# Attention with queries stationary: another order of a step's work on TensorE, ScalarE and VectorE

**Trace summary.** The page is one execution under the profiler, slowest core; times in us unless marked ns, Lnnn a source line. Parts: engine busy times, 40 slices in busy tenths (PEclk is TensorE's granted clock), DMA queues, the critical chain, the costliest instruction groups (busy, mean ns, idle before and its releaser), DMA issues.

```text
span 3017.8 us, 40213 instructions
## 1 busy us (share of the span) xinstructions
PE 2881.9 (95%) x15900; PEld 2728.3 (90%) x15900; DVE 1342.5 (44%) x1683; ACT 1018.6 (34%) x1496; POOL 77.9 (3%) x86
## 2 busy tenths in 40 slices
PE   8999999999999999999788888899999999999998
PEld 7899889899999999899777777799899999999997
DVE  3322232444445444578677676744522222222225
ACT  4322332232233223344466666632321121221222
POOL 0000000000000001100000000001000000000001
PEclk9999999999999999999899999999999999999999
DMA  4232223111111112031111111102111111111122
GB/s 168 95 99 78 78 94 127 65 43 56 56 42 56 42 56 70 18 98 56 60 56 53 54 56 56 59 34 98 67 59 56 60 65 56 57 69 56 56 82 87
DMA packets 88106, 203.00 MB, mean 67 GB/s; under 512 B 9476, under 2 KB 64260, under 8 KB 73832
## 3 DMA queue, kind: packets, MB, share of 16 engines
q1 hardware_dynamic: 88040, 202.09, 19.9%
HBM read 171.86 MB, written 30.21 MB: 67 GB/s over the span
## 4 chain that ended last, share of the span: by engine, by line
PE 86%; ACT 5%; DVE 5%; issue 3%; DMA 0%; SPq 0%; POOL 0%; DVEq 0%; ACTq 0%; POOLq 0%
PE PS L116 15%; PE PS L117 15%; PE PS L118 15%; PE PS L1413 4%; PE PS L397 3%; PE PS L399 3%; PE PS L398 3%; PE PS L422 3%; PE PS L423 3%; PE PS L424 3%; PE PS L553 2%; PE PS L554 2%; PE PS L555 2%; PE PS L1423 2%; PE PS L490 1%
## 5 line engine op out<-in xcount | busy, mean ns | idle before, releaser
L116 PE MATMUL PS<-XH,WH 128*128 128x400 f32 x2176 | 753.3, 346 | 4.6 <-ACT G L681 3.8
L118 PE MATMUL PS<-XH,WL 128*128 128x400 f32 x2176 | 747.2, 343 | 0.0
L117 PE MATMUL PS<-XL,WH 128*128 128x400 f32 x2048 | 706.9, 345 | 0.0
L116 PEld LDWEIGHTS PS<-XH,WH 128*128 128x128 f32 x2176 | 409.9, 188 | 9.9 <-ACT G L681 7.1
L118 PEld LDWEIGHTS PS<-XH,WL 128*128 128x128 f32 x2176 | 408.4, 188 | 0.0
L117 PEld LDWEIGHTS PS<-XL,WH 128*128 128x128 f32 x2048 | 384.7, 188 | 0.0
L1657 DVE TENSOR_TENSOR WL<-RAW,WH 128x1024 fp32r<-128x1024 f32 x86 | 105.4, 1225 | 525.9 <-ACT WH L1651 525.9
L86 ACT ACTIVATE WH<-RAW 128x1024 fp32r<-128x1024 f32 x120 | 127.1, 1060 | 549.7 <-PE PS L118 366.2
L92 DVE TENSOR_TENSOR WL<-RAW,WH 128x1024 fp32r<-128x1024 f32 x120 | 146.8, 1224 | 318.5 <-ACT WH L86 317.3
L1651 ACT ACTIVATE WH<-RAW 128x1024 fp32r<-128x1024 f32 x86 | 91.3, 1061 | 536.9 <-PE PS L118 531.9
L397 PE MATMUL PS<-CH,KWH 128*128 128x338 f32 (+1 forms) x512 | 168.0, 328 | 13.1 <-DVE CL L373 13.1
(11 more groups left out here) (239 smaller groups left out, 5082.2 us busy)
## 6 DMA issues: line engine op xcount, KB each, us to landing
RAW<-weights_dram SPq DMA_DIRECT2D x111, 1024.0 KB, 4.8
a_KRAW<-keys_scratch SPq DMA_DIRECT2D x32, 411.0 KB, 3.1
a_VRAW<-values_scratch SPq DMA_DIRECT2D x32, 384.0 KB
R<-context_dram SPq DMA_DIRECT2D x8, 1352.0 KB, 6.5
R<-context_dram SPq DMA_DIRECT2D x7, 1536.0 KB, 7.2
values_scratch<-VS SPq DMA_DIRECT2D x40, 256.0 KB
keys_scratch<-KS SPq DMA_DIRECT2D x8, 768.0 KB, 6.0
keys_scratch<-KS SPq DMA_DIRECT2D x8, 676.0 KB, 5.4
```

Of the source, the lines that this page charges most:

```text
L116: pe.matmul(out, wh, xh[:, k, cols], start=(k == 0), stop=False)
L117: pe.matmul(out, wh, xl[:, k, cols], start=False, stop=False)
L118: mm = pe.matmul(out, wl, xh[:, k, cols], start=False, stop=(k == KT - 1))
```

**Old kernel.**

- time, median of 3 runs: 3019.11 us (3014.55 to 3020.76)
- the profiled execution's own time: 3019.54 us
- its span in the trace: 3017.8 us
- granted TensorE clock, mean of the span: 0.981
- TensorE matmul busy: 2881.9 us, 95%
- VectorE busy: 1342.5 us, 44%
- ScalarE busy: 1018.6 us, 34%
- attention stage in the trace: 1484 to 1970 us, about 486 us

**Task.**

```python
k_full = jnp.concatenate([k_ctx, k], axis=1)       # 722 + 100 keys
v_full = jnp.concatenate([v_ctx, v], axis=1)
k_full = jnp.repeat(k_full, rep, axis=2)           # rep = 4 query heads for each
v_full = jnp.repeat(v_full, rep, axis=2)
scores = jnp.einsum('blhd,bmhd->bhlm', q, k_full) * scale + mask
probs = jax.nn.softmax(scores, axis=-1)
out = jnp.einsum('bhlm,bmhd->blhd', probs, v_full)
```

**Modification.** It gives the three engines another order of the same work inside a step, and adds a wait on `e_lo` ahead of the turning of chunks 2, 3 and 4. No instruction that computes is added or taken away.

```diff
--- before.py
+++ after.py
@@ -1419,6 +1419,9 @@
                 if k == 0:
 
                     pe.wait_ge(exped, 16 * b + (4 * v + 4 + 2))
+                if k in (2, 3, 4):
+
+                    pe.wait_ge(e_lo, 28 * b + (KC * v + k + 1))
                 for j in range(GRP):
                     mm = pe.transpose(c.PS[0:rows[k], turn_bank(v, k), j * T:(j + 1) * T],
                                       E[:, slot(v, j), k * P:k * P + rows[k]], c.ID[0:T, 0:T])
@@ -1456,19 +1459,19 @@
                     turn(b, v, 0)
                     turn(b, v, 1)
                     ahead(1)
+                    spread_inverse(b, v)
+                    turn(b, v, 2)
+                    turn(b, v, 3)
                     weigh(b, v, 0)
-                    turn(b, v, 2)
-                    weigh(b, v, 1)
-                    turn(b, v, 3)
-                    weigh(b, v, 2)
                     ahead(2)
                     turn(b, v, 4)
-                    spread_inverse(b, v)
+                    weigh(b, v, 1)
+                    weigh(b, v, 2)
                     weigh(b, v, 3)
                     turn(b, v, 5)
                     weigh(b, v, 4)
+                    turn(b, v, 6)
                     ahead(3)
-                    turn(b, v, 6)
                     weigh(b, v, 5)
                     weigh(b, v, 6)
 
@@ -1520,23 +1523,23 @@
                         if nxt is not None:
                             exponentials(*nxt, j)
 
+                    if second is not None:
+                        keys_hi(*second)
                     turned_hi(b, v, 0)
                     turned_hi(b, v, 1)
-                    ahead(0)
-                    if second is not None:
-                        keys_hi(*second)
-                    turned_hi(b, v, 2)
-                    ahead(1)
-                    turned_hi(b, v, 3)
                     if second is not None:
                         queries_hi(*second)
+                    ahead(0)
+                    turned_hi(b, v, 2)
+                    turned_hi(b, v, 3)
+                    ahead(1)
                     turned_hi(b, v, 4)
-                    spread_out(b, v)
-                    ahead(2)
-                    turned_hi(b, v, 5)
                     if nxt is not None:
                         values_hi(*nxt)
+                    turned_hi(b, v, 5)
+                    spread_out(b, v)
                     turned_hi(b, v, 6)
+                    ahead(2)
                     ahead(3)
 
             act.wait_ge(c.unit_done, U_WO - U_RET)
@@ -1604,9 +1607,9 @@
                         if nxt is not None:
                             maximum(*nxt, j)
 
-                    inverse(b, v)
                     if prev is not None:
                         output(dve, *prev)
+                    inverse(b, v)
                     ahead(0)
                     turned_lo(b, v, 0)
                     turned_lo(b, v, 1)
@@ -1615,15 +1618,15 @@
                     if second is not None:
                         keys_lo(*second)
                     turned_lo(b, v, 3)
+                    turned_lo(b, v, 4)
                     if second is not None:
                         queries_lo(*second)
                     ahead(2)
-                    turned_lo(b, v, 4)
                     turned_lo(b, v, 5)
+                    turned_lo(b, v, 6)
+                    ahead(3)
                     if nxt is not None:
                         values_lo(*nxt)
-                    ahead(3)
-                    turned_lo(b, v, 6)
 
             keys_lo(0, 0)
             queries_lo(0, 0)
```

**Effect.** Change in run time: -3.1%.

| | before | changed |
|---|---|---|
| median | 3019.94 us (4 runs) | 2922.73 us (4 runs, 2921.36 to 2927.77) |
| ratio | | 0.9685, 95% interval 0.9668 to 0.9701 |
| profiled execution: its own time, span | 3019.54, 3017.8 us | 2922.00, 2920.2 us |
| granted clock over the span | 0.981 | 0.991 |
| one step, mean of 30 intervals | 15.34 us | 12.22 us |

The kernel is 97 us faster, and the stage accounts for it: from the first to the last reciprocal the trace counts 475.9 us before and 381.7 us after. Of the 97.6 us between the two spans that leaves 3.4: behind the last reciprocal the changed kernel is 3.6 us shorter, and its first reciprocal comes 0.3 us later. Ahead of the stage nothing moved.

What follows compares the result with a forecast made beforehand. TensorE was to become the bound: the short step less waits of 1.7 and 0.3 us, about 12.5 us, plus 0.4 gives 12.9; 2.43 x 31 = 75 us saved, so 2,944 us, range 2,924 to 2,976.

Steps and rivals of the forecast that it cites:

- The main cause: Seam between steps: VectorE does values' low half and last maximum before the seventh low half; TensorE waits 1.73 us.
- The cover: Seam: the last two weighings and next step's first scores, about 2.3 us, cover the last maximum and exponential.
- turning chunks 2 and 3 ahead of the first weighing: Earlier in each step: this removes TensorE's short wait for the turned weights' low half, 0.3 us.
- The mis-sized term: Attention stage: a new step of 12.9 us against a mean of 15.33, saving 2.43 us over 31 steps.
- the two waits: TensorE's waits each step for the turned weights' low half: long 1.7 us at the seam, short 0.3 us.
- the 0.4 us added for remaining waits and low clock: New step: 0.4 us for what waits remain and some low clock, raising about 12.5 to 12.9 us.
- The clock: Attention stage: long steps, 16.1 against 14.55 us, carry a lower-clock stretch behind the idle seam.
- The way to the other side: Step's end: values' reload of 10 us or more delays ScalarE, TensorE idles 3 us a step; 3,035 us, slower chance 0.03.

**Why the prediction was right, and what it sized wrong.**

It forecast 2,944 us; measured were 2922.73 us, 1.3 us under the low end of its range. It expected a gain of 75 us and it was 97.

**The main cause was right.** The kernel is faster because TensorE no longer runs dry at the seam between two steps. The prediction said that VectorE did the values' low half and the last maximum ahead of the seventh chunk's low half, and that TensorE waited for it. Moving only the values' low half (1.09 us) to the end of VectorE's list in the old kernel cut that wait from 1.73 to 0.66 us and the kernel from 3021.6 to 2963.6 us. With the ends of all three lists in the new order and the rest old, it took 2944.1 us: 77.5 us of the gain are the seam.

**The cover was right.** The last two weighings and the next step's first scores were to hide the last maximum and exponential. In the trace the weight loader works on them from 1802.84 to 1805.55 us, and the exponential is done at 1805.17, some 0.4 us before they end. No wait of TensorE for another engine is left in steady steps.

**Middle and ends do not add.** The prediction booked 0.3 us for turning chunks 2 and 3 ahead of the first weighing, as a gain by itself. With the new ends it is one: 2944.1 against 2922.7 us, a step of 12.90 against 12.22. Without them the new middle made the kernel slower, 3053.4 against 3021.6 us: TensorE still ran dry at the seam, 1.94 us instead of 1.73, a wait of 0.58 us came up ahead of the sixth chunk's weighing, and the clock fell in most steps.

**The mis-sized term is the new step, 12.9 us; it measured 12.22.** The error of 0.68 us times 31 is 21 us, all of the miss. It has two parts. The first is the price of the two waits. The prediction took 1.7 and 0.3 us for them, the idle time of the matmul rows, 2.0 us together; the short step fell by 2.33 us. The distance from one weight load to the next gives this number. In the kernel before, at the long and at the short wait:

```profile
1908.68 0.19 PEld L1439 LDWEIGHTS PS<-XH,XL 128*128 128x128 f32 x1
...
1910.93 0.18 PEld L1437 LDWEIGHTS PS<-XH 54*128 54x128 f32 x1 [2.06 <-DVE XL L1594]
```

```profile
1901.60 0.50 PEld L1423 LDWEIGHTS PS<-ID,a_E 100*128 100x128 f32 x4
...
1902.59 0.19 PEld L1437 LDWEIGHTS PS<-XH 128*128 128x128 f32 x1 [0.49 <-DVE XL L1594]
```

The changed kernel, without a wait for VectorE, at the same long place and at a turning with a weighing right behind it:

```profile
1803.14 0.19 PEld L1442 LDWEIGHTS PS<-XH,XL 128*128 128x128 f32 x1
...
1803.59 0.18 PEld L1440 LDWEIGHTS PS<-XH 54*128 54x128 f32 x1 [0.27 <-issue]
```

```profile
1800.27 0.49 PEld L1426 LDWEIGHTS PS<-ID,a_E 100*128 100x128 f32 x4
...
1800.70 0.19 PEld L1440 LDWEIGHTS PS<-XH 128*128 128x128 f32 x1
```

The long wait cost 2.25 less 0.45, that is 1.80 us, and the short one, ahead of the third chunk's weighing, 0.99 less 0.43, 0.56 us: 2.36 us together, beside the 2.33 measured. The idle time on the matmul's row was too small (1.73 and 0.30), and at the long wait the gap on the loader's row too large (2.06), since 0.27 us of it stay in the changed kernel. The other part of the error is the 0.4 us added for remaining waits and low clock: TensorE was busy 360.00 of 360 us at a granted clock of 1.00, so this was nothing.

**The clock was right in kind, and all of it came back.** Long and short steps of the old kernel differed by about 1.53 us, in every second step: about 23 us of the 97 are clock, and about 70 (2.33 us in 30 steps) are idle time. The windows of the old kernel behind a seam that was idle for 1.74 us, until 1880.28:

```profile
1880.00:1882.00 2.00, 1.72 (x8) 1.36 (x9) 0.98 (x3) 0.82 (x2) 0.86 (x1) 0.97 0.62 200
1882.00:1884.00 2.00, 2.00 (x13) 1.88 (x12) 1.02 (x1) 0.47 (x1) 0.00 (x0) 0.50 0.00 0
1884.00:1886.00 2.00, 2.00 (x10) 1.74 (x10) 1.21 (x3) 1.84 (x5) 0.00 (x0) 0.68 0.00 0
1886.00:1888.00 2.00, 1.77 (x14) 1.49 (x12) 1.53 (x3) 1.52 (x3) 0.00 (x0) 1.00 0.00 0
```

The third number from the end is the granted clock: it fell to 0.50 about 2 us after the seam. The Trainium skill, "TensorE: Matmul & The Clock Gate", section "A second HAM failure mode: psum-queue depth-cycling", tells of a kernel whose short idles between groups of matmuls let the clock swing between half and full rate; this trace agrees, with 0.50 and 1.00.

**The way to the other side did not come.** It was that the values' reload, asked for later, would come too late for ScalarE. The reload is issued at 1805.26 and 1805.78 us, and ScalarE takes the values at 1811.60, 6.3 us later, right behind its own work and without a wait:

```profile
1811.20 0.51 ACT L1510 ACTIVATE XH<-PS 128x400 fp32r<-128x400 f32 x1 [0.62 <-PE PS L1426]
1811.60 0.95 ACT L1496 ACTIVATE XH<-a_VRAW 128x896 fp32r<-128x896 f32 x1
```

The first maximum did queue behind the values and the output, at no cost. With each maximum cut by 0.4 us the step stayed at 12.22 us: TensorE sets it.

**What to carry to other kernels.**

When two steps overlap on engines that run in order, look at what the engine that feeds the bottleneck does just ahead of the last piece that the bottleneck waits for; work that is needed only a step later belongs behind it. Match the orders of all engines at that seam: with ScalarE's end alone left old, the kernel took 2965.8 us instead of 2922.7. A new order for one part of the step, with the seam left open, gained nothing here and cost clock: 3053.4 us instead of 3021.6.

**What the runs showed of the hardware.**

- The gap in front of a matmul was up to 0.34 us longer on the weight loader's row than on the matmul's (1.00 and 0.66 us with the values last on VectorE in the old kernel), and what the wait cost lay between the two at the seam. The distance of a marker that comes once a step, or of two weight loads with the wait and without it, gives the cost.
- Short idle times cost their own length, long ones more. Seams of 1.74 us (before) brought a stretch at 0.50 in every second step, and seams of 1.94 us with a second wait of 0.58 us (the changed kernel with all three ends left old) in most steps. With one gap of 0.97 us a step (the changed kernel with VectorE's end left old) the clock was 1.00 from 1512 us on. No clean threshold follows: with waits of 0.57 and 0.39 us a step (the changed kernel with ScalarE's end left old) it fell, by the length of the steps, in two of 30, and no run shows why in these two.
- Eight transposes in a row took the weight loader 0.66 us to the next load (1805.55 to 1806.21 us), four ahead of a weighing 0.43 us (1800.27 to 1800.70). That does not show a gain by grouping: the kernel before turned chunks 0 and 1 together too, and the changed kernel's second group of eight, chunks 2 and 3 behind the spread, took 0.94 us (1795.65 to 1796.59), no less than two groups of four.
